# Attention keys transposed by DMA, zero matmuls in the waits of TensorE, and another end of the last expert slot, in a fused graph-transformer layer

### What does this kernel compute?

```python
xn = layernorm(x)
# graph attention: e = exp(-leaky_relu(al[src] + ar[dst])), rows summed by segment, elu
# linear attention: softmax over q's 64 features, softmax over the rows for k
q, k, v = split_heads(xn @ w_qkv.T)             # 16 heads of 64
context = einsum('bhnd,bhne->bhde', softmax(k, axis=-2), v)
attn    = einsum('bhnd,bhde->bhne', softmax(q, axis=-1), context)
x = x + gnn(xn) + attn @ w_proj.T + b_proj
# experts: top 2 of 8 by the logits of an RMS norm
y = sum_e w_e * ((silu(xf @ W1a_e + b1a_e) * (xf @ W1b_e + b1b_e)) @ W2_e + b2_e)
x = x + y
```

### Which lines change?

- The transposes of K on TensorE go. ScalarE writes the high half of the exponential to an f16 buffer (`k_hl[0]`) and issues a DMA transpose of its 128 x 1280 elements; VectorE writes the low half, and ScalarE issues a second transpose for it. `k_exp` has one buffer instead of two. ScalarE does this between its evictions of the count windows.
- At the start TensorE multiplies zeros 20 times ahead of the first transposes and 8 times behind them; the zeros are set earlier by GpSimd; the transposes of the second row tile come behind the fourth of eight steps of the first product, and its norm one weight conversion later.
- In the routing TensorE multiplies zeros 12, 6, 22 and 20 times between its small matmuls (bank 0, 512 columns).
- In each slot but the first VectorE adds the last slot's result to `acc` ahead of the low half of `hidt` instead of behind it.
- The last slot's second layer writes banks 0 and 1, one after the other, without waiting for the last `acc`; VectorE makes the gated result in `ga` and `gb`, and adds it to `acc` when the rows are there.

```diff
@@ -182,7 +182,8 @@
         kv = [[at(f"kv{m}{p}", 80 + 20 * m + 10 * p, [P, NT, HALF], F16) for p in range(2)] for m in range(2)]
-        k_exp = [at(f"k_exp{u}", 120 + 5 * u, [P, NP], F32) for u in range(2)]
+        k_exp = at("k_exp", 120, [P, NP], F32)
+        k_hl = [at(f"k_hl{p}", 125 + 2.5 * p, [P, NP], F16) for p in range(2)]
         ctxt = [at(f"ctxt{p}", (130, 186)[p], [P, NPAIR, P], F16) for p in range(2)]
@@ -520,10 +521,11 @@
             pool.memset(eps_ln[:, :], EPS_LN).then_inc(const_set, 1)
+            pool.memset(zero_h[:, :], 0.0).then_inc(const_set, 1)
             pool.memset(ident[:, :], 0.0).then_inc(const_set, 1)
...
             pool.memset(valid[:, :], 1.0).then_inc(const_set, 1)
-            pool.wait_ge(const_set, 4)
+            pool.wait_ge(const_set, 5)
             pool.affine_select(out=ident[:, :], in_=ident[:, :], compare_op=ALU.not_equal, fill=1.0, base=0,
@@ -729,6 +729,7 @@
                     xt_high(0, 0)
+                if g == 1:
                     ln_norm(1, 1)
@@ -760,35 +761,48 @@
             for kh in range(2):
-                def k_turn(c):
-                    for b, n in enumerate((4, 4, 2)):
-                        q = 12 * kh + 3 * c + b
-                        evict_counts(counted(kh, c + 1, 2 + b) if c < 3 else counted_v(kh, 0, 1))
-                        act.wait_ge(kt_mm, q + 1)
-                        act.activation(kv[0][0][:, 4 * b:4 * b + n, c * P:(c + 1) * P],
-                                       ps[:, 6, 0:n * P].rearrange("p (k n) -> p k n", k=n), ACT.Copy, scale=K_UP).then_inc(kt_hi, 1)
+                def k_high(c):
+                    q = 4 * kh + c
+                    act.wait_ge(ke_ready, q + 1)
+                    if q:
+                        act.wait_ge(kt_ld, 32 * q)
+                    act.activation(k_hl[0][:, :], k_exp[:, :], ACT.Copy, scale=K_UP).then_inc(k_hi, 1)
+                    act.wait_ge(k_hi, q + 1)
+                    act.dma_start_transpose(kv[0][0][:, :, c * P:(c + 1) * P], k_hl[0][:, :]).then_inc(kt_ld, 16)
+                def k_low_turn(c):
+                    q = 4 * kh + c
+                    act.wait_ge(k_lo, q + 1)
+                    act.dma_start_transpose(kv[0][1][:, :, c * P:(c + 1) * P], k_hl[1][:, :]).then_inc(kt_ld, 16)
                 for c in range(4):
...
                     if c:
-                        k_turn(c - 1)
+                        k_high(c - 1)
+                    evict_counts(counted(kh, c, 3))
+                    if c:
+                        k_low_turn(c - 1)
                     evict_counts(counted(kh, c, 7))
                     act.wait_ge(km_ready, q + 1)
-                    act.wait_ge(ke_zero, 4)
-                    if q >= 2:
-                        act.wait_ge(kt_mm, 3 * (q - 1))
-                    act.activation(k_exp[u][:, 0:N], banks(3 * ((c + kh) % 2), 3)[:, 0:N], ACT.Exp, bias=kmax[:, u, 1:2],
+                    act.wait_ge(ke_zero, 3)
+                    if q:
+                        act.wait_ge(k_lo, q)
+                    act.activation(k_exp[:, 0:N], banks(3 * ((c + kh) % 2), 3)[:, 0:N], ACT.Exp, bias=kmax[:, u, 1:2],
                                    scale=1.0 / (X_UP * W_UP), accum_out=ks[:, q:q + 1]).then_inc(ke_ready, 1)
...
                     if t == 0:
-                        k_turn(3)
+                        k_high(3)
                     evict_counts(counted_v(kh, t, 1))
+                    if t == 0:
+                        k_low_turn(3)
                     if kh == 1 and t == ROW_TILE + 1:
+                        act.wait_ge(k_lo, 8)
                         for b, n in ((0, HALF), (1, HALF), (2, NP - 2 * HALF)):
@@ -953,6 +967,13 @@
         def _(pe):
+            def idle(n, bank):
+                for _ in range(n):
+                    pe.matmul(ps[:, bank, :], zero_h[:, 0:P], zero_h[:, :], start=True, stop=True)
+            pe.wait_ge(const_set, 2)
+            idle(20, 7)
             pe.wait_ge(const_set, 19)
@@ -997,16 +1018,20 @@
             turn_x(0, 0)
+            idle(8, 7)
             for half in range(2):
...
                     if half == 0:
-                        if not (isinstance(t, int) and t == NT - 1):
+                        first = isinstance(t, int) and t == 0
+                        if not (first or isinstance(t, int) and t == NT - 1):
                             turn_x(t + 1, 1 - u)
                         pe.wait_ge(xt_done, 2 * t + 6)
-                    gemm(half, t, u)
+                        gemm(half, t, u, (lambda k: turn_x(1, 1) if k == 3 else None) if first else None)
+                    else:
+                        gemm(half, t, u)
                     if half == 1 and isinstance(t, int):
@@ -1060,21 +1085,8 @@
                 mm.then_inc(gnn_done, 1)
-            K_TURN, V_TURN = (3, 4, 5), (5, 6, 7)
             for kh in range(2):
                 j = J_K[kh]
-                def k_turn(c, b):
-                    n, q = (4, 4, 2)[b], 12 * kh + 3 * c + b
-                    pe.wait_ge(ke_ready, 4 * kh + c + 1)
-                    if q:
-                        pe.wait_ge(kt_done, q)
-                    else:
-                        pe.wait_ge(win_ready, 2)
-                    for k in range(n):
-                        mm = pe.transpose(ps[:, 6, k * P:(k + 1) * P], k_exp[c % 2][:, (4 * b + k) * P:(4 * b + k + 1) * P], ident[:, :])
-                    mm.then_inc(kt_mm, 1)
                 pe.wait_ge(w_done, KD * (j + 1) + 2)
@@ -1094,15 +1106,11 @@
                             mm.then_inc(k_done, 1)
-                        if c and k in K_TURN:
-                            k_turn(c - 1, K_TURN.index(k))
                         for w in range(counted(kh, c, k - 1), counted(kh, c, k)):
...
                     def beside(k):
-                        if t == 0 and k in V_TURN:
-                            k_turn(3, V_TURN.index(k))
                         if kh == 1 and t == ROW_TILE + 1 and k == 3:
@@ -1116,7 +1124,7 @@
                 tiles(pe, v_body, NT - 1)
-                pe.wait_ge(kt_done, 12 * kh + 12)
+                pe.wait_ge(kt_ld, 32 * (4 * kh + 4))
                 pe.wait_ge(g_free, G_BASE[J_V[kh]] + NT + 1)
@@ -1204,21 +1212,24 @@
             tiles(pe, mix_body, 3)
+            pe.wait_ge(x2_ready, NT + 1)
+            idle(12, 0)
             route_turn(NT - 1, 1)
             route(NT - 1)
+            idle(6, 0)
             pe.wait_ge(mask_ready, 1)
...
             pe.matmul(ps[:, 7, 128:128 + NE], ones_b[:, :], before[:, NT, :], start=True, stop=True, skip_group_check=True).then_inc(rank_mm, 1)
+            idle(22, 0)
             for q in range(TOPK * NT):
...
             mm.then_inc(place_mm, 1)
+            idle(20, 0)
             s_reg = pe.alloc_register("pe_slot")
@@ -1299,9 +1310,20 @@
                 expert_pe(2 * j + 1, 1)
+            def down_end(s, slot, e):
+                pe.wait_ge(ew_done, NC * e + NC + 4)
+                pe.wait_ge(hidt_done, s + 1)
+                for b in range(2):
+                    for k in range(KF):
+                        mm = split_mm(pe, [ps[:, b, :]], [hidt[p][:, k, :] for p in range(2)],
+                                      [[ew[slot][p][:, KD + k, b * HALF:(b + 1) * HALF] for p in range(2)]], k == 0, k == KF - 1)
+                    mm.then_inc(end_mm, 1)
             s_end = pe.snap(s_reg, min_val=1, max_val=SLOTS)
             turn_hid(s_end - 1)
-            down(s_end - 1, 1, NE - 1)
+            pe.wait_ge(xgt_done, 2 * s_end + 2)
+            down_end(s_end - 1, 1, NE - 1)
         @block.vector
@@ -1527,21 +1549,20 @@
             for kh in range(2):
-                def k_turn(c):
-                    for b, n in enumerate((4, 4, 2)):
-                        q = 12 * kh + 3 * c + b
-                        o = (slice(None), slice(4 * b, 4 * b + n), slice(c * P, (c + 1) * P))
-                        windows_to(WRING + (counted(kh, c + 1, 2 + b) if c < 3 else counted_v(kh, 0, 0)))
-                        dve.wait_ge(kt_hi, 3 * (4 * kh + c) + b + 1)
-                        dve.scalar_tensor_tensor(kv[0][1][o], ps[:, 6, 0:n * P].rearrange("p (k n) -> p k n", k=n), K_UP,
-                                                 kv[0][0][o], ALU.mult, ALU.subtract).then_inc(kt_done, 1)
+                def k_low(c):
+                    q = 4 * kh + c
+                    dve.wait_ge(k_hi, q + 1)
+                    if q:
+                        dve.wait_ge(kt_ld, 32 * q)
+                    dve.scalar_tensor_tensor(k_hl[1][:, :], k_exp[:, :], K_UP, k_hl[0][:, :], ALU.mult, ALU.subtract).then_inc(k_lo, 1)
                 for c in range(4):
...
                     if c:
-                        k_turn(c - 1)
+                        windows_to(WRING + counted(kh, c, 2))
+                        k_low(c - 1)
                     windows_to(WRING + counted(kh, c, 6))
@@ -1796,8 +1818,8 @@
                 if not very_first:
+                    y_out(s - 1, other)
```

(28 more changed lines are left out.)

### What did one profiled run look like?

One profiled execution on the slowest core, in us unless ns is written; L12 is line 12 of the kernel. 1 busy time (PEld: TensorE's weight loads), 2 busy tenths in 40 slices (PEclk: granted clock), 3 DMA queues, 4 the chain that ended last, 5 costly groups with the idle time before them and its releaser, 6 DMA issues.

```text
span 1215.7 us, 19573 instructions
## 1 busy us (share of the span) xinstructions
PE 1150.2 (95%) x6573; PEld 615.8 (51%) x6574; DVE 801.4 (66%) x1394; ACT 380.1 (31%) x553; POOL 176.7 (15%) x183
## 2 busy tenths in 40 slices
PE   6999999999999999999999999389999999999993
PEld 3444565566645666654444555244544444454451
DVE  6874577657753778648885877758485674757632
ACT  5522232213222222223453233145143251433310
POOL 3500010001100121100002211011121121212210
PEclk9999999999999999999999999589999999999997
DMA  7302112212121434324445554399584856746320
GB/s 249 124 27 60 44 51 63 68 57 68 59 60 46 125 122 149 111 70 106 97 118 147 188 167 147 100 326 357 178 303 137 292 205 230 261 136 231 104 82 36
DMA packets 85453, 167.23 MB, mean 138 GB/s; under 512 B 31354, under 2 KB 32170, under 8 KB 85392
## 3 DMA queue, kind: packets, MB, share of 16 engines
q1 hardware_dynamic: 49648, 113.19, 27.7%
q0 software_dynamic: 13984, 48.00, 11.9%
q10 hardware_dynamic: 21760, 5.25, 2.2%
HBM read 128.76 MB, written 34.22 MB: 134 GB/s over the span
## 4 chain that ended last, share of the span: by engine, by line
PE 80%; DVE 9%; issue 3%; ACT 3%; DMA 2%; DVEq 1%; SPq 0%; POOL 0%; ACTq 0%; POOLq 0%
PE ps L306 24%; PE ps L307 24%; PE ps L309 24%; DVE ew L361 4%; PE ps L1026 3%; PE ps L1234 1%; DVE acc L1775 1%; PE ps L1180 1%; PE ps L1076 1%; DMA xg<-xf_scratch,slot_sb 1%; DVE xgt L1765 1%; DMA stage_h<-in_W 1%; ACT ew L355 1%; PE ps L1242 1%; DVEq L1816 1%
## 5 line engine op out<-in xcount | busy, mean ns | idle before, releaser
L306 PE MATMUL ps<-w,xt 128*128 128x512 f16 x480 | 182.9, 381 | 1.0 <-DVE q_s L1614 1.0
L307 PE MATMUL ps<-w,xt 128*128 128x512 f16 x480 | 182.7, 381 | 0.0
L309 PE MATMUL ps<-w,xt 128*128 128x512 f16 x480 | 182.7, 381 | 0.0
L306 PE MATMUL ps<-ew,xgt 128*128 128x512 f16 x368 | 141.1, 384 | 1.5 <-DVE xgt L1765 1.5
L307 PE MATMUL ps<-ew,xgt 128*128 128x512 f16 x368 | 141.1, 383 | 0.0
L309 PE MATMUL ps<-ew,xgt 128*128 128x512 f16 x368 | 110.4, 382 | 0.0
L306 PE MATMUL ps<-h,adj 128*128 128x342 f16 x300 | 88.9, 308 | 0.0
L307 PE MATMUL ps<-h,adj 128*128 128x342 f16 x300 | 88.8, 308 | 0.0
L309 PEld LDWEIGHTS ps<-w,xt 128*128 (+1 forms) x480 | 47.0, 98 | 57.1 <-issue 0.8
L908 ACT ACTIVATE ga<-ga 128x512 f32<-128x512 f32 x23 | 14.5, 630 | 196.5 <-DVE ga L1787 196.5
L1787 DVE SCALAR_TENSOR_TENSOR ga<-ps,eb 128x512 f32<-128x512 f32 x23 | 15.8, 689 | 90.0 <-PE ps L309 90.0
(11 more groups left out here) (283 smaller groups left out, 2171.4 us busy)
## 6 DMA issues: line engine op xcount, KB each, us to landing
est<-in_W1a SPq DMA_DIRECT2D x64, 256.0 KB, 4.4
est<-in_W1b SPq DMA_DIRECT2D x64, 256.0 KB, 5.3
est<-in_W SPq DMA_DIRECT2D x32, 512.0 KB
stage<-in_wqkv SPq DMA_DIRECT2D x48, 256.0 KB, 2.8
cnt<-cnt_scratch POOLq DMA_DIRECT2D x10, 640.0 KB, 5.3
cnt_scratch<-cnt_sb POOLq DMA_DIRECT2D x26, 240.0 KB, 2.7
x_in<-in_x SPq DMA_DIRECT2D x10, 512.0 KB, 4.2
x<-in_x SPq DMA_DIRECT2D x10, 512.0 KB, 3.3
```

The costliest lines, as they stand in the source:

```text
L306: pe.matmul(o, lhs[0], rhs[n][0], start=first, stop=False, skip_group_check=True)
L307: pe.matmul(o, lhs[0], rhs[n][1], start=False, stop=False, skip_group_check=True)
L309: mm = pe.matmul(o, lhs[1], rhs[n][0], start=False, stop=last, skip_group_check=True)
```

### What were the times without the change?

| what | value |
|---|---|
| time, median of 3 (lowest to highest) | 1216.6 us (1216.38 to 1217.05) |
| the profiled execution: its own time, its span | 1217.43 us, 1215.7 us |
| busy: PE, DVE, ACT, POOL | 95%, 66%, 31%, 15% |
| chain that ended last: PE, DVE, issue, ACT, DMA | 80%, 9%, 3%, 3%, 2% |
| PE's waits: for x_n, oh_row, xfm, oh_gate, acc | 11.8, 6.2, 5.1, 4.6, 4.1 us |
| transposes of K on PE (L1076) | 80, between 151.0 and 338.3 us |
| PE at work on eight x, xfm or xg blocks to transpose, at 1.2 and at 2.4 GHz | 1.95 to 1.97 us, 1.04 us |
| last slots: the scatter of the last but one issued, the last one's, end of the span | 1194.59, 1206.78, 1215.7 us |

### What was expected?

TensorE was taken to bound nearly the whole span; K -8, routing and first slot -4, end -4.5 and start -0.5 were summed to -17 us, giving 1200 us, range 1193 to 1208.

### Did it help?

Faster: a run takes 1.6% less time than it did.

The changed kernel took 1197.55 us (median of 4, 1196.1 to 1199.31) against 1216.82 us (1216.38 to 1218.11) of the kernel before on the same chip: a ratio of 0.9841, 95% interval 0.9824 to 0.9858, 17 to 21 us less. The profiled execution took 1196.99 us with a span of 1195.2 us, 20.5 us under the span before.

A forecast was written before the change was run, and what follows sets the result against it.

The forecast's parts named there:

- Routing and first slot: From routing into the first expert slot: zeros hold TensorE's clock at 2.4 GHz, so transposes and matmuls run faster, -4 us.
- K: K stage: 14.7 us of TensorE transposes and eviction waits go, 7 come back as waits for count evictions, net -8 us.
- Given back: K stage: ScalarE's long transpose issues delay count evictions; TensorE waits perhaps 2 us in four of six chunks, 7 us counted.
- End: Kernel's end: the last but one result is added about 3.2 us earlier, fewer additions follow the last gather, -4.5 us.
- Start: Kernel's start: the first product begins earlier, but the third tile's norm holds TensorE again, -0.5 us.
- The slower end: Whole kernel: the strongest way to a slower result, about 1228 us; slower was given a chance of 0.05.
- two conditions: Routing zeros at 1.2 GHz last 8.5 to 9.4 us, costing some 7; ScalarE's issues stall TensorE 3 us at all eight chunks.

### Why was the prediction right in its sum, and where its terms were wrong?

The forecast was 1200 us, within 1193 to 1208, faster; measured were 1197.55 us. The main cause of the measured 20.5 us of span is two things. One is the order of two operations of VectorE in every expert slot but the first, where the last slot's result is now added to `acc` ahead of the low half of `hidt` and not behind it: exchanged alone in the kernel before, this brought the kernel to 1205.9 us and the span down by 11.3 us, and put back alone in the changed kernel, it brought the span up by 12.3 us. The other is the transposes of K by DMA, which shorten the K and V stages by 7.2 us. The zeros add nothing measurable. The sum of the forecast came close by luck: a term of 8.4 us that was missing covered one of 4 us that did not come.

- **The slots between the second and the last: not forecast, -8.4 us.** The exchange of the two operations was read for the last slot alone. The step that failed was to take nearly the whole span, the slots with it, for bound by TensorE. TensorE was busy for over 19 of every 20 us there, but the 0.76 us that were missing about once per expert were VectorE, late at the change of expert; the list of waits had them, seven for `hid` (4.6 us, 2.8 of it in the first slot) and seven for `xgt` (3.3 us), and the sum has no term for them. VectorE waited 2.9 us for ScalarE's half of `hidt` with two additions and nine conversions still to do. With the additions ahead of that half, a slot takes 16.85 us each time, where at the changes of expert one took 17.30 and the next 17.59 us; with the old order put back, those are back.
- **Routing and first slot: forecast -4, measured -0.3 up to the second slot.** The mechanism was right as far as it went: the first slot's matmuls run at 2.4 GHz throughout. Three things took it back. The clock fell again behind the small matmuls of 28 columns (granted 0.68 on average in the 3 us from 774 us), so the 20 zeros behind them took 6.16 us, and TensorE came to the gate's matmuls 1.3 us after their operands were ready. VectorE then waited 2.49 us for the biases, which were issued at 787.2 to 788.1 us and had landed at 796.3; the DMA engines were busy without a pause in the last microseconds of that (share 1.04, about 400 GB/s). And this lengthened TensorE's wait for `hid` from 2.8 to 4.1 us, with the granted clock at 0.50 for 6.7 us from 799.0 us on, where the kernel before had it at 0.50 for 3.3 us at this place. With all zeros left out and the rest of the change kept, the kernel took 1196.37 us, no longer than with them.
- **K: forecast -8, measured -7.2, but its parts were off.** The 80 transposes were 8.8 us of TensorE, as forecast. The waits at the change to V were 4.2 us by the stretches (3.4 in the list of waits), not 6: from the last exponential of the first half of K to the first of the second half 85.57 us became 82.38, and so much, 3.2 us, went in the second half too, each time with 1.1 us of transposes in it. Given back were 5.8 us, against 7 forecast: in the six chunks 6.6 us of transposes went, but from the first to the last exponential of a half 49.62 and 50.03 us became only 49.26 and 49.55. The price of the DMA transpose's issue in ScalarE's queue was mis-sized: 1.27 to 1.42 us (once 2.34) for 1280 columns, where 3.0 had been scaled from 1.21 us for 512. The waits came all the same, since ScalarE's copy of 1.26 us to f16 stands in front of the eviction too. This copy goes with the transpose by DMA: the Trainium skill ("DMA: Bandwidth & Descriptors", DMA Transpose (X-bar)) has the plain DMA transpose issued from SyncE or ScalarE alone and, on its ucode path, on 2-byte types only. The trace agrees as far as it goes: the transposes are of f16 and stand in ScalarE's queue.
- **End: forecast -4.5, measured -5.0.** With the new order alone the time from the last transposes of `hid` to the end fell from 26.5 to 22.6 us; with the second layer in banks of its own, and the result made ready while the rows are gathered, it is 21.5 us (24.4 with the old order).
- **Start: forecast -0.5, measured +0.4.** The first product began 2.3 us earlier (12.06 instead of 14.38 us), but the third tile's norm held TensorE for 2.24 us, after which its transposes took 1.80 instead of 1.09 us and the next five matmuls 0.55 to 0.63 instead of 0.38. The earlier start made a wait, and behind the wait the granted clock was 0.50 from 20.8 to 24.1 us.
- **The slower end (about 1228 us) did not come.** Of its two conditions, one came in part: 22 and 20 zeros lasted 6.37 and 6.16 us, of which the last 20 overran by 1.3 us. The stalls of the counts were four of 0.7 to 1.8 us, not eight of 3.

That a wait loses more than itself is seen twice in the changed kernel: the clock fell right behind 2.24 us of idling at the start and near the end of 4.14 us in the first slot, and the next matmuls started 0.43 us apart instead of 0.22. The Trainium skill says the same of waits for DMA ("TensorE: Matmul & The Clock Gate", HAM oscillation — how this bites in real kernels): TensorE is throttled in the wait, and the next batch starts cold. The trace agrees, with these numbers.

What stays open: how much of the K stage's 7.2 us lasts without the new order. With the K part alone in the kernel before, the kernel took 1213.29 us (ratio 0.9924 to 0.9962), and in its profiled execution 3.5 us were lost again in the slots: TensorE waited 6.3 us for gathered rows, nearly all of it behind gathers whose issue held GpSimd for 5.4 us instead of 2.0. Why those issues took so long is not known. With the new order in both, the kernel without the K part took 1205.9 us and the one with it (and with the new start and end, without zeros) 1196.37 us; there 7.1 us were still won at the last slot.

### What carries over to other kernels?

A TensorE that is busy for 98.6% of a stage (357.16 of 362.25 us in the slots of the kernel before) can still wait at a regular place: list one landmark per iteration, and compare the shortest pitch with the others. Where an engine waits in order for another's half of a result, put work that is already possible into that wait; here an exchange of two lines was worth 11 us of 1217. Zeros to keep the clock up won nothing measurable here: a late load of biases set the end of what ran faster, and part of the zeros themselves ran at half the clock.

### What did the runs show of the hardware that was not expected?

- A DMA transpose of 128 x 1280 f16 elements held ScalarE's queue for 1.27 to 1.42 us (once 2.34) and landed in 3.5 us (median); one of 128 x 512 held it 1.21 us and landed in 2.7 us. For 2.5 times the columns the time in the queue grew by 5 to 17% (once by 93%).
- TensorE's clock fell while it was busy by the records: 20 matmuls of 28 columns filled 771.60 to 774.87 us, and the granted clock, 1.00 at 771 to 774 us, had a mean of 0.68 in the three us behind. The 20 zeros that followed took 6.16 us.
- GpSimd's issue of the gather behind the scatter of an expert's change took 1.97 us in the kernel before and 5.38 us at the same place with the K part alone, and the rows then held TensorE for 2.09 us.
